# An eight-core selective-scan kernel: silus regrouped into four blocks, x projection moved ahead, softplus clamp moved from GpSimd to ScalarE

### What does this kernel compute?

```python
xz = jnp.einsum('blc,dc->bld', xn, in_proj_w)
xb, z = jnp.split(xz, 2, axis=-1)
...
xc = _silu(xc + conv_b[None, :, None]).transpose(0, 2, 1)
x_dbl = jnp.einsum('bld,ed->ble', xc, x_proj_w)
...
dt = jax.nn.softplus(jnp.einsum('blr,dr->bld', dt, dt_w) + dt_b)
A = -jnp.exp(A_log)
def step(h, inp):
    dt_t, B_t, C_t, x_t = inp
    dA = jnp.exp(dt_t[:, :, None] * A[None])
    dBx = (dt_t * x_t)[:, :, None] * B_t[:, None, :]
    h = dA * h + dBx
    y_t = jnp.einsum('bdn,bn->bd', h, C_t)
    return (h, y_t)
...
y = (jnp.moveaxis(ys, 0, 1) + xc * D) * _silu(z)
out = jnp.einsum('bld,cd->blc', y, out_proj_w)
```

### What does the change do?

Three things are done. The three blocks of silus become four, and each stands behind state 11's refill, ahead of the decay of state 15: in tile 2 (x and z of the first pair of tiles), tile 3 (x of the second), tile 4 (x of the third, z of the second) and tile 5 (z of the third). The x projection moves from steps 78 to 83 to steps 75 to 77, and its copy from 84 to 78, and the last two groups of the z projection move behind it (steps 79 to 84); the first projection of dt no longer waits for step 5 of tile 5. The softplus's clamp, a minimum on GpSimd for each of the 48 tiles, becomes two instructions on ScalarE: a relu of |v| - knee, and an exp of the negative of that with the bias -knee. The transposed multiplication at state 12 goes to 11, some normalisation and scaling steps move by one to four places, and the stores of x and z and the load of the next input are put in another order on the DMA queue.

```diff
@@ -67,26 +67,26 @@
...
 RV = 3
-TURN_STATE_AT, TIMES_CT_AT = (8, 10, 13), (8, 12, 14)
+TURN_STATE_AT, TIMES_CT_AT = (8, 10, 13), (8, 11, 14)
...
 MEAN_AT, CENTRE_AT, SQUARE_AT = 3, (5, 6, 8), (5, 6, 8)
-VAR_AT, RSTD_AT, NORM_AT, LN_AFFINE_AT = 10, 11, (13, 15, 17), (14, 16, 18)
+VAR_AT, RSTD_AT, NORM_AT, LN_AFFINE_AT = 10, 11, (14, 15, 17), (15, 16, 18)
 OUT_EARLY = (87, 88, 90, 92, 94)
...
 QUIET = 3
-IN_SLOTS = [g for g in range(22, 78) if g % NS >= QUIET]
-SILU_AT = (48, 64, 80)
-X_AT, COPY_X_AT, TURN_C_AT, COPY_CT_AT, SCALE_AT = (78, 79, 83), 84, 86, 91, (86, 89, 94)
+IN_SLOTS = [g for g in range(22, 75) if g % NS >= QUIET]
+LAST_Z_STEPS, LAST_Z_COPIES = ((79, 79, 79), (83, 83, 84)), (80, 84)
+X_AT, COPY_X_AT, TURN_C_AT, COPY_CT_AT, SCALE_AT = (75, 76, 77), 78, 86, 91, (89, 93, 94)
 GATE_AT, PACK_AT = 3, 5
-DT_AT = (4, 4, 4, 4, 4, 5)
-SOFTPLUS_EXP_AT, SOFTPLUS_CLAMP_AT, SOFTPLUS_LOG_AT, DT_X_AT = 5, 10, 7, 14
+DT_AT = 4
+SOFTPLUS_EXP_AT, SOFTPLUS_SMALL_AT, SOFTPLUS_LOG_AT, DT_X_AT = 5, 6, 7, 14
 SUM_AFTER = 11
@@ -114,13 +115,20 @@
...
+    if k >= 16:
+        return LAST_Z_STEPS[k - 16][j]
     before = sum(steps_of(n) for n in range(k)) + j
-    return IN_SLOTS[len(IN_SLOTS) * before // sum(steps_of(n) for n in range(18))]
+    return IN_SLOTS[len(IN_SLOTS) * before // sum(steps_of(n) for n in range(16))]
...
+    if k >= 16:
+        return LAST_Z_COPIES[k - 16]
     return step_at(k, steps_of(k) - 1)
+SILU_X, SILU_Z = (1, 3, 4), (2, 5, 6)
@@ -462,10 +474,14 @@
...
-            def store_silu(q, k):
-                sp.wait_ge(s_si, q * 6 + 2 * k + 2)
+            def store_x(q, k):
+                sp.wait_ge(s_si, q * 6 + SILU_X[k])
                 sp.dma_start(xc_d[q, :, 2 * k:2 * k + 2, :], xc[:, 2 * k:2 * k + 2, :]).then_inc(s_xcs[k], 16)
+            def store_z(q, k):
+                sp.wait_ge(s_si, q * 6 + SILU_Z[k])
                 sp.dma_start(z_d[q, :, 2 * k:2 * k + 2, :], zt[:]).then_inc(s_zs[k], 16)
@@ -533,14 +549,16 @@
...
                     if 2 <= d < 5 and q < NCH:
-                        store_silu(q, d - 2)
+                        store_x(q, d - 2)
+                        if d != 3:
+                            store_z(q, d // 2 - 1)
                     if d == 5 and q == NCH:
...
                         load_xj(q, 0)
+                        store_bc(q)
                         if q + 1 < NCH:
                             load_x(q + 1, q + 1)
-                        store_bc(q)
                         sp.wait_ge(s_bcs, q * 16 + 16)
@@ -675,12 +695,28 @@
...
-            def silu(q, k):
+            def silu_x(q, k):
...
+            def silu_z(q, k):
...
+            def silus(q, d):
+                if d == 2:
+                    silu_x(q, 0)
+                    silu_z(q, 0)
+                elif d == 3:
+                    silu_x(q, 1)
+                elif d == 4:
+                    silu_x(q, 2)
+                    silu_z(q, 1)
+                else:
+                    silu_z(q, 2)
                 act.preload_act_table_set(EXP_LN)
@@ -701,11 +737,18 @@
...
                 act.wait_ge(s_sex, 3 * m + 1)
+                nc.scalar.activation(sp_small[:], sp_exp[:], ACT.Relu, bias=minus_knee[:, 0:1]).then_inc(s_knee, 1)
                 nc.scalar.activation(sp_exp[:], sp_exp[:], ACT.Exp, scale=-1.0).then_inc(s_sex, 1)
...
+            def softplus_small(i, d):
+                m = i * ND + d
+                act.wait_ge(s_knee, m + 1)
+                nc.scalar.activation(sp_small[:], sp_small[:], ACT.Exp, scale=-1.0, bias=minus_knee[:, 0:1]).then_inc(s_scl, 1)
@@ -832,6 +875,11 @@
...
             act.wait_ge(s_prep, N_PREP)
+            nc.scalar.activation(split[:], minus_knee[:], ACT.Exp).then_inc(s_split, 1)
+            act.wait_ge(s_split, 1)
+            nc.scalar.activation(minus_split[:], split[:], ACT.Identity, scale=-1.0).then_inc(s_split, 1)
+            nc.scalar.activation(past_split[:], split[:], ACT.Identity, bias=past_split[:, 0:1]).then_inc(s_split, 1)
+            act.wait_ge(s_split, 3)
             nc.scalar.activation(log_split[:], log_split[:], ACT.Ln, bias=past_split[:, 0:1]).then_inc(s_ssq, 1)
@@ -871,11 +920,15 @@
...
                         if n == SUM_AFTER:
+                            if q < NCH and d >= 2:
+                                silus(q, d)
                             refill(m, SUM_AFTER + 1 + RD)
...
                             softplus_exp(*after)
+                        if n == SOFTPLUS_SMALL_AT and after[0] < NCH:
+                            softplus_small(*after)
                         if n == SOFTPLUS_LOG_AT and after[0] < NCH:
@@ -894,8 +947,6 @@
...
                                 copy_in(q, k)
-                        if g in SILU_AT:
-                            silu(q, SILU_AT.index(g))
                         if g == COPY_X_AT:
@@ -1169,14 +1220,6 @@
...
-            def softplus_clamp(i, d):
-                m = i * ND + d
-                pool.wait_ge(s_sex, 3 * m + 2)
-                pool.wait_ge(s_dt, m)
-                nc.gpsimd.tensor_scalar(sp_small[:], sp_exp[:], LOG_SPLIT, None, ALU.min).then_inc(s_scl, 1)
-            softplus_clamp(0, 0)
             dt_x(0, 0)
@@ -1199,8 +1242,6 @@
...
                             times_c(*((i, d - 1) if d > 0 else (i - 1, ND - 1)), n - LAG + NS)
-                        if n == SOFTPLUS_CLAMP_AT and (d < ND - 1 or i + 1 < NCH):
-                            softplus_clamp(*((i, d + 1) if d < ND - 1 else (i + 1, 0)))
                         if n == DT_X_AT and (d < ND - 1 or i + 1 < NCH):
@@ -1245,6 +1286,8 @@
...
                         pe.wait_ge(s_iev, q * 18 + k - 1)
+                    if k == 16:
+                        pe.wait_ge(s_xd, q + 1)
                 dst = p_g[k % 2][:]
@@ -1273,8 +1316,8 @@
...
                 if third == 0:
-                    pe.wait_ge(s_iev, q * 18 + 17 if q else ND)
-                pe.wait_ge(s_si, q * 6 + 2 * third + 1 if q else third + 1)
+                    pe.wait_ge(s_iev, q * 18 + 15 if q else ND)
+                pe.wait_ge(s_si, q * 6 + SILU_X[third] if q else third + 1)
                 for t in range(third * 2, third * 2 + 2):
@@ -1363,6 +1406,8 @@
...
                 pe.wait_ge(s_xd, q + 1)
+                if q:
+                    pe.wait_ge(s_iev, q * 18 + 17)
                 for b in range(NT):
@@ -1414,7 +1459,7 @@
...
                         g = d * NS + n
-                        if n == DT_AT[d] and (d < ND - 1 or q < NCH):
+                        if n == DT_AT and (d < ND - 1 or q < NCH):
                             project_dt(*((i, d + 1) if d < ND - 1 else (q, 0)))
```

More of the change, by code:

```diff
@@ L106 @@
 LOG_SPLIT = 2.0 ** -6
+KNEE = 6.0 * float(np.log(2.0))
 SERIES_SCALE, SERIES_MID, SERIES_REST = 3 ** -0.5, -0.75 * 3 ** -0.5, 0.8125
@@ L277, in scan_layer @@
         minus_split = sb("minus_split", [P, 1])
+        minus_knee = sb("minus_knee", [P, 1])
+        split = sb("split", [P, 1])
         past_split = sb("past_split", [P, 1])
@@ L347, in scan_layer @@
         s_scl = sem("softplus_clamped")
+        s_knee = sem("softplus_past_knee")
+        s_split = sem("softplus_split")
         s_ssq = sem("softplus_square_and_ln")
@@ L556, in body @@
                                 load_zj(i, d)
+                            if k == 2:
+                                store_z(q, 2)
             chunks(body)
@@ L848, in _ @@
             softplus_exp(0, 0)
+            softplus_small(0, 0)
             softplus_log(0, 0)
@@ L921, in _ @@
             nc.vector.memset(log_split[:], 0.0).then_inc(s_prep, 1)
-            nc.vector.memset(minus_split[:], -LOG_SPLIT).then_inc(s_prep, 1)
-            nc.vector.memset(past_split[:], 1.0 + LOG_SPLIT).then_inc(s_prep, 1)
+            nc.vector.memset(minus_knee[:], -KNEE).then_inc(s_prep, 1)
+            nc.vector.memset(past_split[:], 1.0).then_inc(s_prep, 1)
             def centre(q, j):
```

### What does the profiler show before the change?

How to read it: one execution, slowest core, us unless ns; L and a number is a source line. 1 busy time by engine, 2 the same in 40 slices (tenths; PEclk the granted TensorE clock), 3 DMA queues, 4 the chain that set the end, 5 groups by cost and what they waited for, 6 DMA issues and landing times. The chain is left out here.

```text
span 1726.9 us, 23759 instructions; the slowest of 8 cores (1710.9 to 1726.9 us)
## 1 busy us (share of the span) xinstructions
PE 1453.8 (84%) x7276; PEld 913.7 (53%) x7276; DVE 1480.1 (86%) x1757; ACT 1240.0 (72%) x3011; POOL 1349.4 (78%) x745
## 2 busy tenths in 40 slices
PE   1879997999889987998799879987998776659996
PEld 0336664565555545554455455555554555437763
DVE  5469888988899999998999899998999999974664
ACT  1477878679778986898689878987798777643421
POOL 0089897898889998999899989998899999950100
PEclk9877888788789999999899999998999887789998
DMA  7270118102440234113511351126111631110111
GB/s 236 75 213 25 37 38 250 45 13 74 129 147 32 73 111 160 37 54 96 188 44 38 90 210 43 37 87 213 43 38 69 213 107 36 50 55 19 36 36 42
DMA packets 40750, 152.89 MB, mean 89 GB/s; under 512 B 6613, under 2 KB 6837, under 8 KB 34222
## 3 DMA queue, kind: packets, MB, share of 16 engines
q1 hardware_dynamic: 40046, 148.22, 26.2%
q0 software_dynamic: 576, 3.15, 0.5%
HBM read 113.85 MB, written 35.13 MB: 86 GB/s over the span
## 5 line engine op out<-in xcount | busy, mean ns | idle before, releaser
L1158 POOL TENSOR_TENSOR dbx<-u,bb 128x1024 f32<-128x1024 f32 x384 | 904.4, 2367 | 15.6 <-issue 9.3
L753 ACT ACTIVATE p_da<-dt,neg_a 128x512 f32<-128x512 f32 x768 | 526.4, 688 | 16.2 <-DVE dt L989 6.7
L1015 DVE TENSOR_TENSOR_SCAN h<-p_da,state_h,dbx 128x512 f32<-128x512 f32 x384 | 484.6, 1268 | 51.7 <-ACT p_da L753 39.8
L1001 DVE TENSOR_TENSOR_SCAN p_da<-p_da,state_v,dbx 128x512 f32<-128x512 f32 x384 | 481.7, 1273 | 4.7 <-ACT p_da L753 2.9
L1169 POOL TENSOR_TENSOR hc_g<-h,cc 128x512 f32<-128x512 f32 x240 | 306.3, 1276 | 61.7 <-DVE h L1015 60.4
L1342 PE MATMUL p_yt<-ident,hc_v 128*128 128x128 f32 x1536 | 248.1, 294 | 30.5 <-DVE hc_v L1025 30.2
L1342 PEld LDWEIGHTS p_yt<-ident,hc_v 128*128 128x128 f32 x1536 | 198.0, 152 | 136.5 <-issue 95.3
L1254 PE MATMUL p_g<-xs,win 128*128 128x512 f32 x504 | 253.2, 628 | 3.3 <-ACT xc L672 3.3
L1025 DVE TENSOR_TENSOR hc_v<-cc,p_da 128x512 f32<-128x512 f32 x384 | 251.8, 666 | 4.8 <-PE p_yt L1342 4.8
L783 ACT ACTIVATE state_v<-p_da 128x1 f32<-128x1 f32 x384 | 65.4, 170 | 162.0 <-DVE hc_v L1025 161.5
L1250 PE MATMUL p_g<-xb,cdiag 128*128 128x512 f32 x336 | 173.8, 628 | 0.0
(11 more groups left out here) (180 smaller groups left out, 1946.3 us busy)
## 6 DMA issues: line engine op xcount, KB each, us to landing
bb<-bc_spill SPq DMA_DIRECT2D x32, 1024.0 KB, 16.5
cc<-bc_spill SPq DMA_DIRECT2D x16, 1024.0 KB, 12.1
xc_spill<-xc SPq DMA_DIRECT2D x24, 512.0 KB, 2.6
xj<-xc_spill SPq DMA_DIRECT2D x48, 256.0 KB, 4.3
zj<-z_spill SPq DMA_DIRECT2D x48, 256.0 KB, 4.1
z_spill<-zt SPq DMA_DIRECT2D x22, 512.0 KB, 4.0
cc<-bc_spill SPq DMA_DIRECT2D x8, 768.0 KB, 19.9
xc<-in_x SPq DMA_DIRECT2D x8, 768.0 KB, 12.3
```

Of the source, the lines that this page charges most:

```text
L753: nc.scalar.activation(p_da[ring_at(m, n) % RD][:], dt[:, d % 2, :], ACT.Exp, scale=neg_a[:, d, n:n + 1])\
L1001: nc.vector.tensor_tensor_scan(psum, psum, dbx[:, e % RB, :], state_v[:, d, k:k + 1], ALU.mult, ALU.add).then_inc(s_scan, 1)
L1015: nc.vector.tensor_tensor_scan(h[:, h_slot(m, n), :], psum, dbx[:, e % RB, :], state_h[:, d, k:k + 1], ALU.mult, ALU.add).then_inc(s_scan, 1)
L1158: nc.gpsimd.tensor_tensor(dbx[:, (m * NS + n) % RB:(m * NS + n) % RB + PB, :], both, bb[:, n:n + PB, :], ALU.mult)\
```

### How long did it take before?

| What | Value |
|---|---|
| Time, median of 3 runs | 1715.89 us |
| The profiled execution's own time | 1728.69 us |
| Its span (the slowest core, core 6) | 1726.9 us |
| Busy VectorE | 1480.1 us (86%) |
| Busy TensorE | 1453.8 us (84%) |
| Busy GpSimd | 1349.4 us (78%) |
| Busy ScalarE | 1240.0 us (72%) |

### What did the forecast say?

The prediction took VectorE's scans to set the pace, with ScalarE's order what counts: 28 us of decay waits gone less 6 us for late decays gives 22 us, so 1694 us, range 1664 to 1718 us.

### Did it help?

New time over old: 1.0299, so slower.

The changed kernel took 1798.1 us (median of 5 runs, 1772.68 to 1813.84). Against the kernel before the ratio is 1.0299, with a 95% interval from 1.023 to 1.0368: 3% slower. The profiled execution took 1772.68 us, with a span of 1770.9 us.

The account below looks back on a forecast made before the run.

Parts of the forecast that it names:

- VectorE paces, and the clamp is off GpSimd's path: Scans: VectorE sets the pace, hardly waiting for GpSimd; removing the clamp's 71.3 us from GpSimd is worth little alone.
- Most of a silu block hides behind state 11, since VectorE has 8 us of work from scan 11 on before it needs state 15: Scan 11 to state 15: some 8 us cover most of a 4.7 us block; 70% of 39.8 us idle goes, 28 us.
- Where the block stands is what counts: ScalarE's order: 4.7 us silu blocks outlast the decays in hand; 18 blocks stand beside 20 VectorE waits of 1.6 us.
- The clamp's 67 us on ScalarE cost 6 us, as its slack holds them on the average: ScalarE: 67 us of clamp plus 18 us of table loads fit 121.8 us slack on average; late decays give 6 us back.
- The x projection, moved ahead, has no cost: Chunk's edge: the sum has no term for this move; B and C, loaded earlier there, are not in it.
- The way to the other side: ScalarE becomes the bound, 1747 us: Silu blocks stall scans 1.5 us, softplus bursts 0.6 us: 42 + 29 us against 40 back, about 1747 us; slower 0.14.

### Why was the prediction wrong?

The forecast was 1694 us, 1.3% faster; the kernel became 3.0% slower. **The main cause is two new costs on engines that run in order: TensorE waits once a chunk for the copy of the x projection, and the clamp's two instructions make ScalarE late in every tile.** The gain that was to outweigh the clamp, 28 us from silus hidden behind state 11, did not come. By the shortest of the eight cores' spans the change cost 68 us (1754.4 against 1686.9). With the z projection group that waits for that copy issued two to three steps later, 30 of them came back; with the clamp put back on GpSimd, 26; with both, 53 (1701.7 us). These figures include TensorE's clock (the changed kernel's cores were granted 0.925 at the most, those of the kernel before up to 0.956): on cores at an equal clock of 0.92 the change cost 42 us (1755 against 1713), and with both undone 10 to 15 were left. The other 16 us by the shortest span, beside a kernel before of 1685.4 us, were not taken apart by a run; in that kernel VectorE still waited 55.0 + 3.6 us for decays from 300 to 1400 us, against 32.3 + 2.3 before, most of it behind the silu blocks.

- *VectorE paces, and the clamp is off GpSimd's path.* Right. GpSimd lost 72.7 us of work and gained nothing: its waits for scans from 300 to 1400 us rose from 44.0 to 118.5 us.
- *Most of a silu block hides behind state 11, since VectorE has 8 us of work from scan 11 on before it needs state 15.* Wrong. VectorE did have some 8.1 us (727.73 to 735.82 in one tile), but the estimate started ScalarE's clock at scan 11. ScalarE came to state 11 3.0 us late, with softplus, copies and multiplications just before it, and began the block when VectorE was 2.0 us from state 15. Of these 3.0 us, 2.1 stood in the trace of the kernel before, in the same tile. The four blocks of that chunk stalled the scans by 3.30, 1.76, 2.80 and 1.97 us, and VectorE's waits for decays from 300 to 1400 us rose from 32.3 + 2.3 to 60.8 us instead of falling by 70%. With the clamp off ScalarE they were still 48.7, so the four blocks stalled the scans more than the old three even without it: the 28 us that the forecast took as gained were not there.
- *Where the block stands is what counts.* Wrong in size. With the blocks behind the decay of state 15 the waits for decays fell by 23 us from 300 to 1400 us, but those at the gate rose by 22, and with the z group already later the move was worth 2 us of 1724. A block that an engine has no time for is not hidden by moving it one instruction.
- *The clamp's 67 us on ScalarE cost 6 us, as its slack holds them on the average.* Wrong in size, by a factor of about four with the clock and two without it: undoing it gave 26 us of the shortest span, 13 at an equal clock; making it alone in the old kernel cost 22 us (1707.0 against 1685.4), some 9 at an equal clock (the ratio of the times, 1.0031 from 0.9978 to 1.0084, does not show it). The slack of 121.8 us was read over 1100 us; between the softplus at state 5 and the silu block behind state 11 the timeline of the changed kernel shows none in the tiles read (721.50 to 733.78, 751.21 to 762.95 and 779.42 to 791.25 us), and the 1.4 us a tile were put there.
- *The x projection, moved ahead, has no cost.* This step was left out altogether. The z group at step 79 writes the PSUM bank that the x projection's copy reads. TensorE had the projection ready at 795.59 us, ScalarE copied it at 800.17, behind the rest of the silu block and four decays, and TensorE idled for 4.39 us; the products of C behind it in its order were late, and VectorE stood for 3.45 us at the product buffers and for 1.43 us at the gate. With the group two to three steps later the 22.3 us of waits on product buffers from 300 to 1400 us were gone.
- *The way to the other side: ScalarE becomes the bound, 1747 us.* It had half of the cause, ScalarE, and not TensorE's wait. It put 1.5 us at each of the four blocks, where the trace shows 1.76 to 3.30; the measured times were 1773 us and above.

The stall fed itself through TensorE's clock. It was at 1.00 before the wait and through it, that is at 2.4 GHz; after 4.39 us of idling the next 4.4 us were granted 0.61, a mix of the two levels, and six instructions of the z group took 4.51 us, 0.75 us each. With the group later, at a clock of 1.00, eight of them took 3.60 us, 0.45 each. The Trainium skill, in "TensorE: Matmul & The Clock Gate", section "What's actually happening", says that the array is throttled by default and that activity releases the throttle, to 2.4 GHz from 1.2; the trace agrees, with 0.61 behind 4.39 us without a matmul.

### What carries over to other kernels?

When work moves to an engine with slack, read that engine's slack in the stretch between the two steps where it lands, not over the span: 121.8 us of waiting over 1100 us held none between states 5 and 11 of two of the tiles that got a silu block, and the trace of the kernel before showed that (751.41 to 760.58 and 779.57 to 788.84 us). When a step is moved earlier, look for what it shares with the steps that now stand close behind it (here one PSUM bank, freed by another engine's copy), because an engine that runs in order holds back everything behind the wait. An engine that has to copy out a result runs that copy at its own place in its order, and that place, not the moment the result is ready, is when the next user may start.

### What did the runs show of the hardware?

- The span of a core goes with the granted TensorE clock: the kernel before took 1687 us on cores at 0.952 and 1713 us at 0.92. It does so where VectorE paces too: from 300 to 1400 us of one execution, scan alone, VectorE got through 1127 instructions on core 1, at 0.95, and 1115 on core 6, at 0.93. Which of the two brings the other is not shown by this. The changed kernel reached 0.92 on its fastest cores, and with the z group later and the clamp back 0.95; behind its 4.39 us stall of TensorE 0.61 was granted, so a stall can also cost through the clock.
- A change of ScalarE's table took 1.32 us, from the end of one activation (733.76) to the start of the next (735.08), the load itself 1.28. The Trainium skill, in "ScalarE: Activation LUTs", section "What ACT_TABLE_LOAD costs", counts a drain of about 1.38 us on top of the load; in this trace the load begins 0.02 us behind the decay, so the measurement decides for 1.3 us here.
